# Eight layers in one kernel: register loads a step earlier, first batches in place, inverse sums through bf16 parts

**Profiler page.** The page is one execution under the profiler, slowest core; times in us unless marked ns, Lnnn a source line. Parts: engine busy times, 40 slices in busy tenths (PEclk is TensorE's granted clock), DMA queues, the critical chain, the costliest instruction groups (busy, mean ns, idle before and its releaser), DMA issues. The chain is left out here.

```text
span 1713.4 us, 33768 instructions
## 1 busy us (share of the span) xinstructions
PE 1259.4 (74%) x10348; PEld 857.4 (50%) x10348; DVE 1012.8 (59%) x3594; ACT 830.4 (48%) x2049; POOL 458.0 (27%) x721
## 2 busy tenths in 40 slices
PE   4999758888586499999995888857816755945376
PEld 3666524444475266666663444446713444833265
DVE  3666556676643577676673766665335865348453
ACT  2555325555363466666662455535625523634343
POOL 1111131111374111111113111126631324323542
PEclk9999959999599699999997889978967875967588
DMA  4000040000112400000000000001120001010012
GB/s 141 12 12 12 10 136 4 6 6 3 38 54 69 140 5 4 3 3 3 6 1 10 7 7 6 3 25 42 48 60 1 2 2 40 29 33 0 16 40 70
DMA packets 47909, 47.46 MB, mean 28 GB/s; under 512 B 6968, under 2 KB 40384, under 8 KB 47808
## 3 DMA queue, kind: packets, MB, share of 16 engines
q1 hardware_dynamic: 41664, 33.62, 6.4%
q0 software_dynamic: 6144, 12.60, 2.5%
HBM read 28.50 MB, written 11.53 MB: 23 GB/s over the span
## 5 line engine op out<-in xcount | busy, mean ns | idle before, releaser
L1146 ACT ACTIVATE lt_wts<-lt_psum_keys 128x768 f32<-128x768 f32 x128 | 104.2, 814 | 95.5 <-PE lt_psum_keys L985 95.5
L1261 DVE TENSOR_REDUCE lt_mx<-lt_psum_rows 128x2 f32<-128x256 f32 x136 | 57.2, 421 | 109.5 <-PE lt_psum_rows L985 109.2
L475 POOL DMA_INDIRECT rows_y<-e_acc,e_p_index x96 | 93.1, 970 | 96.6 <-DVE e_acc L506 83.1
L467 POOL DMA_INDIRECT e_xg<-rows_x,e_p_index x96 | 94.7, 986 | 90.6 <-DVE e_p_index L438 62.5
L1867 ACT ACTIVATE at_wts<-at_masked,at_nmax 128x128 f32<-128x128 f32 (+1 forms) x256 | 112.7, 449 | 0.4 <-DVE at_nmax L1947 0.4
L1448 PE MATMUL e_psum_bank<-e_xg,e_w 128*128 x624 | 94.1, 296 | 24.1 <-DVE e_hT L1545 12.8
L1955 DVE COPY at_wtsT<-at_psum_turned 128x384 f32<-128x384 f32 x128 | 65.3, 552 | 69.2 <-PE at_psum_turned L1709 69.2
L1448 PEld LDWEIGHTS e_psum_bank<-e_xg,e_w 128*128 128x128 f32 x624 | 80.1, 201 | 40.2 <-issue 40.2
L1858 ACT ACTIVATE at_sizes<-at_psum_bank 128x384 f32<-128x384 f32 x128 | 55.8, 488 | 91.7 <-PE at_psum_bank L1674 91.3
L506 DVE SCALAR_TENSOR_TENSOR e_acc<-e_psum_bank,e_p_mask,e_acc 128x128 f32 x124 | 43.5, 350 | 90.0 <-PE e_psum_bank L2543 57.1
L1262 DVE TENSOR_REDUCE lt_mx<-lt_psum_rows 128x2 f32<-128x512 f32 x136 | 92.4, 680 | 0.0
(11 more groups left out here) (448 smaller groups left out, 3512.0 us busy)
## 6 DMA issues: line engine op xcount, KB each, us to landing
e_acc<-rows_y SPq DMA_DIRECT2D x24, 256.0 KB, 4.0
rows_x<-e_xg SPq DMA_DIRECT2D x16, 256.0 KB, 2.3
lt_xin<-tokens SPq DMA_DIRECT2D x20, 128.0 KB, 2.0
e_W<-in_L_ffn_w SPq DMA_DIRECT2D x2, 1024.0 KB, 7.1
e_W<-in_L_ffn_W SPq DMA_DIRECT2D x1, 2048.0 KB
e_xg<-rows_x,e_p_index POOLq DMA_INDIRECT x96, 2.5
rows_y<-e_acc,e_p_index POOLq DMA_INDIRECT x96, 2.2
la_xin<-tokens SPq DMA_DIRECT2D x9, 128.0 KB, 2.0
```

What stands on the lines that cost most here:

```text
L467: self.nc.gpsimd.indirect_dma_start(self.xg[:, b, :], None, self.m.rows_x, at)\
L475: self.nc.gpsimd.indirect_dma_start(self.m.rows_y[0:self.places.K * ROWS_X, :], at, self.acc[:, b, :], None)\
L1146: nc.scalar.activation(wts[:, n % 4, :, :], key_unit[:, :, 0:3 * P], ACT.Exp, scale=float(DL) ** -0.5).then_inc(key_free.sem, 1)
L1261: nc.vector.tensor_reduce(mx[:, 0, two], unit[:, :, 0:P], AX.X, ALU.max)
```

**Old kernel.**

| | before |
|---|---|
| measured, median of 3 runs | 1717.14 us (1713.7 to 1717.89) |
| the profiled execution: its own time, its span | 1715.27 us, 1713.4 us |
| granted TensorE clock, mean | 0.857 |
| busy TensorE / weight load / VectorE / ScalarE / GpSimd | 1259.4 / 857.4 / 1012.8 / 830.4 / 458.0 us |

**Reference program.**

```python
# softmax attention: 8 batches of 256 tokens, 16 heads of 64
scores = jnp.einsum('bhqd,bhkd->bhqk', q, k) / np.sqrt(DK)
logits = jnp.where(causal, jnp.abs(scores), -jnp.inf)
w = jax.nn.softmax(logits, axis=-1)
o = jnp.einsum('bhqk,bhkd->bhqd', w, v)
return o @ Wo + bo
...
# experts, top 2
probs = jax.nn.softmax(t @ router_w, axis=-1)
vals, idx = jax.lax.top_k(probs, K)
...
hid = silu(t @ w1[e]) * (t @ w3[e]);  y_e = hid @ w2[e]
```

**Modification.** Three parts. (1) In the expert units the register loads of a unit are made one step earlier in each engine's list. (2) The first batch of four stages is read from the token tensor itself, instead of from a copy that a DMA makes; the first DMA still runs, and later batches are read from copies as before. (3) The inverse sums: GpSimd splits them to three bf16 parts (12 columns for each tile of tokens), TensorE turns them with a bf16 identity to 12 rows, ScalarE copies these to bf16, and TensorE multiplies them with a 0/1 matrix (`pick`) that adds the three parts and repeats each head's row on 64 partitions. ScalarE's copy to `inverse` and VectorE's product stay.

```diff
 # softmax attention, GpSimd
-                    pool.wait_ge(*rows_done(i, g - 1))
+                    pool.wait_ge(*parts_done(i, g - 1))
-                nc.gpsimd.tensor_copy(wide[:, g % 2], rtotal[:, :, 4 * g:4 * g + 4].unsqueeze(3).to_broadcast([P, TB, 4, DH]))\
-                  .then_inc(wide_ready.sem, 1)
+                own, part = rtotal[:, :, 4 * g:4 * g + 4], lambda k: parts[:, g % 2, :, k, :]
+                nc.gpsimd.tensor_copy(part(0), own).then_inc(part_steps.sem, 1)
+                pool.wait_ge(*part_steps(i, 3 * g + 1))
+                nc.gpsimd.tensor_tensor(rest[:, g % 2], own, part(0), ALU.subtract).then_inc(part_steps.sem, 1)
+                pool.wait_ge(*part_steps(i, 3 * g + 2))
+                nc.gpsimd.tensor_tensor(part(1), rest[:, g % 2], ones, ALU.mult).then_inc(part_steps.sem, 1)
+                pool.wait_ge(*part_steps(i, 3 * g + 3))
+                nc.gpsimd.tensor_tensor(part(2), rest[:, g % 2], part(1), ALU.subtract).then_inc(parts_ready.sem, 1)
...
 # softmax attention, TensorE
-            def totals(i, g, last_batch=False):
-                pe.wait_ge(*wide_ready(i, g + 1))
+            def parts_turn(i, g, last_batch=False):
+                pe.wait_ge(*parts_ready(i, g + 1))
...
+                for t in range(TB):
+                    last = nc.tensor.matmul(ps_r[0:12, t * P:(t + 1) * P], parts[:, g % 2, t].rearrange("p k h -> p (k h)"),
+                                            m.ident_bf[:], start=True, stop=True)
+                last.then_inc(parts_done.sem, 1)
+            def totals(i, g):
+                pe.wait_ge(*partsT_ready(i, g + 1))
                 for j in range(2):
-                    for t in range(TB):
-                        at = j * S + t * P
-                        last = nc.tensor.transpose(ps_r[:, at:at + P],
-                                                   wide[:, g % 2, t, 2 * j:2 * j + 2, :].rearrange("p h d -> p (h d)"), m.ident)
+                    last = nc.tensor.matmul(ps_r[:, j * S:(j + 1) * S], pick[:, j, :], partsT[:, g % 2, :],
+                                            start=True, stop=True)
                 last.then_inc(rows_done.sem, 1)
...
                     turn(i, n, end)
+                    if n in (2, 4, 6):
+                        parts_turn(i, n // 2 - 1, end)
+                    elif n == 0 and prev is not None:
+                        parts_turn(prev, 3)
                     if n:
                         values(i, n - 1)
...
 # softmax attention, ScalarE
             def inverse_rows(i, g):
+                act.wait_ge(*parts_done(i, g + 1))
+                nc.scalar.copy(partsT[:, g % 2, :], ps_r[0:12, 0:S]).then_inc(partsT_ready.sem, 1)
                 act.wait_ge(*rows_done(i, g + 1))
...
 # experts, TensorE (top 1 alike, with a lag of 1)
             def up(u):
-                rows = pe.value_load(places.at_block[0:1, u:u + 1], min_val=0, max_val=(NBK - 1) * P)
...
             def down(u):
-                expert = pe.value_load(places.at[0:1, u:u + 1], min_val=0, max_val=(E - 1) * F0)
...
                 if u < NU:
                     up(u)
+                where(u + 1)
+                whose(u - LAG)
                 if u >= LAG:
                     down(u - LAG)
...
 # experts, ScalarE: whose(u + 2) behind the activation of unit u, not ahead of the weight copy
                 nc.scalar.activation(silu[u % 2][:], ps_h[u % DEPTH][:, 0:F0], ACT.Silu).then_inc(silu_ready.sem, 1)
+                whose(u + 2)
...
 # experts, VectorE: the place of the accumulator ahead of the product hT
             for u in range(NU + LAG):
+                if u >= LAG:
+                    at = exchange.where(dve, u - LAG)
...
 # first batches: linear attention, both latent attentions, softmax attention
-                pe.wait_ge(*fetch.ready(f, 16))
                 if i is not None:
+                    pe.wait_ge(*fetch.ready(f, 16))
                     pe.wait_ge(*rows_ready(i, 1))
+                x = m.XN if i is None else fetch.xin
                 for t in range(TB):
-                    last = nc.tensor.transpose(ps_r[:, t * P:(t + 1) * P], fetch.xin[:, t, :], m.ident)
+                    last = nc.tensor.transpose(ps_r[:, t * P:(t + 1) * P], x[:, t, :], m.ident)
```

More of the change, by code:

```diff
@@ L172, in run @@
             m.loads[name].start(sp)
+        sp.wait_ge(*self.ready(0, 16))
         with sp.Fori(0, NT // self.tiles) as i:
@@ L496, in store_x, with where, add @@
             sp.dma_start(tokens[:, own, :], x[:, own, :]).then_inc(self.x_stored.sem, 16)
-    def add(self, dve, b, ps_y, y_done):
+    def where(self, dve, b):
+        return dve.value_load(self.places.at_block[0:1, b:b + 1], min_val=0, max_val=(self.places.NB - 1) * D)
+    def add(self, dve, b, at, ps_y, y_done):
         acc = self.acc[:].rearrange("p b d -> p (b d)")
-        at = dve.value_load(self.places.at_block[0:1, b:b + 1], min_val=0, max_val=(self.places.NB - 1) * D)
         dve.wait_ge(*y_done(b))
@@ L612, in _ @@
             m.loads["latent attention"].start(sp)
+            sp.wait_ge(*fetch.ready(0, 16))
             with sp.Fori(0, NB) as i:
@@ L627, in _, with turn @@
             last.then_inc(WvT_done.sem, 1)
-            def turn(i):
-                pe.wait_ge(*fetch.ready(i, 16))
+            def turn(i, x):
                 for t in range(TB):
-                    last = nc.tensor.transpose(ps_xT[:, t * P:(t + 1) * P], fetch.xin[:, t, :], m.ident)
+                    last = nc.tensor.transpose(ps_xT[:, t * P:(t + 1) * P], x[:, t, :], m.ident)
                 last.then_inc(xin_used.sem, 1)
-            turn(0)
+            turn(0, m.XN)
             pe.wait_ge(*WvT_ready(0))
@@ L705, in _ @@
                     last.then_inc(side_done.sem, 1)
-                turn(i + 1)
+                pe.wait_ge(*fetch.ready(i + 1, 16))
+                turn(i + 1, fetch.xin)
                 pe.wait_ge(*den_steps(i, 2))
@@ L931, in front_in @@
             def front_in(f):
-                pe.wait_ge(*fetch.ready(f, 16))
+                opening = isinstance(f, int) and f == 0
+                if not opening:
+                    pe.wait_ge(*fetch.ready(f, 16))
+                x = m.XN if opening else fetch.xin
                 for t in range(TB):
-                    last = nc.tensor.transpose(ps_xT[:, t * P:(t + 1) * P], fetch.xin[:, t, :], m.ident)
+                    last = nc.tensor.transpose(ps_xT[:, t * P:(t + 1) * P], x[:, t, :], m.ident)
                 last.then_inc(xin_used.sem, 1)
@@ L1222, in front_in @@
             def front_in(f):
-                dve.wait_ge(*fetch.ready(f, 16))
+                opening = isinstance(f, int) and f == 0
+                if not opening:
+                    dve.wait_ge(*fetch.ready(f, 16))
+                x = m.XN if opening else fetch.xin
                 for t in range(TB):
-                    nc.vector.tensor_tensor_reduce(sq[:, t, :], fetch.xin[:, t, :], fetch.xin[:, t, :], 1.0 / D, 0.0, ALU.mult,
+                    nc.vector.tensor_tensor_reduce(sq[:, t, :], x[:, t, :], x[:, t, :], 1.0 / D, 0.0, ALU.mult,
                                                    ALU.add, ms[:, t:t + 1]).then_inc(ms_ready.sem, 1)
@@ L1438, in _, with where, whose @@
             w2 = m.e2_W2[:].rearrange("f e c d -> f (e c d)")
+            rows, expert = {}, {}
+            def where(u):
+                if u < NU:
+                    rows[u] = pe.value_load(places.at_block[0:1, u:u + 1], min_val=0, max_val=(NBK - 1) * P)
+            def whose(u):
+                if 0 <= u < NU:
+                    expert[u] = pe.value_load(places.at[0:1, u:u + 1], min_val=0, max_val=(E - 1) * F0)
             def up(u):
-                rows = pe.value_load(places.at_block[0:1, u:u + 1], min_val=0, max_val=(NBK - 1) * P)
                 if u < NBK:
@@ L1448, in up @@
                     last = nc.tensor.matmul(ps_h[u % DEPTH][:, c * P:(c + 1) * P], w13[u % 2][:, c * P:(c + 1) * P],
-                                            tT[:, bass.ds(rows, P)], start=True, stop=True)
+                                            tT[:, bass.ds(rows[u], P)], start=True, stop=True)
                 last.then_inc(up_done.sem, 1)
             def down(u):
-                expert = pe.value_load(places.at[0:1, u:u + 1], min_val=0, max_val=(E - 1) * F0)
                 pe.wait_ge(*hT_ready(u))
@@ L1458, in down @@
                     last = nc.tensor.matmul(ps_y[u % 2][:, 0:D], hT[u % DEPTH][:, c * P:(c + 1) * P],
-                                            w2[:, bass.ds(expert + c * D, D)], start=c == 0, stop=c == C - 1)
+                                            w2[:, bass.ds(expert[u] + c * D, D)], start=c == 0, stop=c == C - 1)
                 last.then_inc(y_done.sem, 1)
@@ L1463, in _ @@
             pe.wait_ge(*places.units_ready(0))
+            where(0)
             norm_turn(0)
@@ L1491, in norm, with whose @@
                   .then_inc(tT_ready.sem, 1)
+            expert = {}
+            def whose(u):
```

(67 more changed lines are left out.)

**Effect.** Change in run time: +2.1%.

The changed kernel takes 1753.11 us (median of 4 runs, 1749.89 to 1760.3) against 1717.43 us before, in runs beside it: a ratio of 1.0211, 95% interval 1.0184 to 1.0237. It is slower by 35.7 us.

The account below looks back on a forecast made before the run. The prediction took TensorE, working through one fixed list, to set the pace in the softmax attention. It summed 1717 + 27 (inverse sums) - 8 (loads) - 6 (first batches) = 1730 us, range 1702 to 1752.

Parts of the forecast that it names:

- the cause in the attention: Softmax attention: TensorE stands at its second group of matmuls until ScalarE's copy, behind the next pair's exponentials, is done; plus 27 us.
- two gains that it set against the loss: Register loads moved in the experts with two choices, minus 8 us; first batch read in place at four stages, minus 6 us.
- the 27 of the sum: Softmax attention: 0.85 us kept for each of 32 groups of row sums, plus 27 us.
- the first step that failed: Softmax attention: of a 1.4 us shift of the projection about a third comes back, 0.85 us kept for each group.
- Its 0.37 us for the copy: Softmax attention: ScalarE's row-sum copy of 256 columns, starting at 735.00, takes 0.37 us.
- its estimate of 0.5 for what follows: Softmax attention: two handovers and two short matmuls after ScalarE's copy take an estimated 0.5 us.
- a third: Softmax attention: share of the 1.4 us shift expected back as later waits of TensorE for VectorE shrink.
- The warning that the gap may only move: Experts with two choices: two loads now stand in a row before the down matmuls, so part of the 0.31 us may move.
- second step that failed: Experts with two choices: removing the 0.31 us gap fully in 32 units of two stages gives 20 us; 8 counted.
- the third step that failed: Start of four stages: reading the first batch in place removes a 2.0 us transfer, 8 us at most, 6 counted.
- The prediction had seen the constant: Softmax attention: it now also waits for a small constant that GpSimd writes, so 6 of 8 us are counted.

**Why the prediction was wrong.**

The forecast was 1730 us, 13 us over the kernel before, with a range to 1752; measured were 1753.1 us, 35.7 us over. The direction and the cause in the attention were as forecast, the size was not, and two gains that it set against the loss were not there. Of the 23 us that the forecast was short, 9 lie in the attention (36.2 us for the 27 of the sum) and 14 in the two gains (8 for the loads, 6 for the first batches), of which about nothing was kept: with the sums put back, and both of these parts in, the kernel took 1714.6 us against 1716.5, with an interval from 6.5 us faster to 3.4 slower.

**The main cause of the loss is TensorE's wait for ScalarE in the new form of the inverse sums.** The new form puts a small ScalarE copy between two groups of matmuls, and in ScalarE's list that copy stands behind the exponentials of the next pair. In the trace of the changed kernel TensorE waits 34.8 us for it, 31 times, up to 1.2 us each. With the sums put back the kernel takes 1714.6 us, so nothing else in the change costs anything that can be measured. With the same instructions and only the copy moved ahead of the exponentials that wait is gone, and the kernel takes 1731.8 us: the place of the copy is worth 21.3 us, and the new form in itself about 15 us.

**How much of the stall comes back: the first step that failed.** The prediction read the place of the copy from the timeline of before and put the next projection 1.4 us later; the copy came exactly there (2.62 us behind the turn of the weights, as ScalarE's copy to `inverse` did before), and the projection 1.24 us later (3.34 us behind the turn instead of 2.10). Its 0.37 us for the copy and its estimate of 0.5 for what follows were measured as 0.34, and 0.38 from the copy's end at 749.99 to the projection. It then let 0.55 of the 1.4 us, which it called a third, come back in later waits and counted 0.85 us for a group, 27 us. That share is the term that failed. Over the last seven batches, 28 groups, the loss is 29.1 us (303.5 against 274.4), 1.04 us for a group, so that about 0.2 us of each shift came back; in the whole stage it is 36.2 us, of which 2.3 lie ahead of the first projection. Of the waits of TensorE before, only that for the values shrank, from 6.5 us (8 times, up to 0.9 us) to 1.8 us. VectorE, which makes the values, now had to wait for TensorE ahead of them (4.7 us, 8 times, against 1.1 us, twice, before), so there it had been behind with its own work. The 23 waits for the turned weights stayed at 8.0 us, in all seven kernels, and those for the queries at 5.3 to 5.4. The likely reading, which no run tests, is that these follow TensorE's own matmuls by a fixed time and move with it, so that only the 6.5 us for an engine with a backlog could come back, of which 4.7 did.

**What the new form does on TensorE: no gain.** With no wait between, the way from the turn to the projection takes 2.13 us instead of 2.10: 0.21 us for the turning of the parts, and 0.32 for the two matmuls that spread them, where the four transposes took 0.49. So there was never a saving on TensorE for the stall to be set against, and moving the copy does not make the change good: it leaves 1731.8 us against 1716.5 of before. Of that rest a small copy on ScalarE accounts for about 2.6 us (in seven of eight batches, in one execution with only such a copy added) and the wait for the constant at the start for 2.8; the other part was not isolated, and a little of it may be the first batch's lower granted clock in that trace (0.92 against 0.97).

**The loads in the expert units: counted as 8 us of gain, measured as none.** The warning that the gap may only move was right, and it moved whole: the up matmuls of the two top-2 stages took 78.0 and 78.3 us before, and 78.1 and 78.3 after. This second step that failed is the size of the gap and what closes it: 0.31 us of idle time was taken for the whole cost, and a place behind longer work for the cure. With the loads of a unit on either side of the down matmuls the period stayed at 2.02 us. With one of the two left out, and with it the register in the address of the up matmuls, it fell to 1.45 us, by 0.57 us. Read from start to start the rows of before had most of this: from the transpose to the up matmuls 0.58 us, and 0.10 with the load left out. So with two loads in a unit TensorE's own list of instructions set the pace, in whichever order they stood, and not its matmuls nor another engine: the two loads take 1.4 us of the 2.03 of a unit in the changed kernel's list (500.4 to 501.8), and the rest of it (501.8 to 502.5, to the next load) holds three waits of 0.05 us and three operations on register addresses of 0.04 to 0.06 us, with 0.1 us or less between. With one load the matmuls set it: 13 of them 0.11 us apart make the 1.45 us, and the load that is left doesn't show. Of the list the edit took 0.7 us for the load and 0.1 for the register address (L1468 at 500.3, the load behind it at 500.4), 0.8 in all; the unit gave back 0.57, where its matmuls leave no idle time. And with the load left out the stage kept little: 21.5 us fewer at TensorE became 8.0 at the last scatter, as GpSimd's 64 gathers and scatters, 1.28 us apart, come to bound it.

**The first batches in place: counted as 6 us of gain, about none kept.** This is the third step that failed. The transfer of 2.0 us did leave the start: TensorE turned its first tokens 1.6 us earlier in the first latent attention and 1.8 us earlier in the softmax attention. In the latent attention the next wait, for keys that GpSimd lays out behind its memsets, grew from 7.4 to 9.0 us, and GpSimd was as late as before (226.5 us both times). The second latent attention did the same: TensorE began 2.1 us sooner after the last sum of the stage before, and its wait for the keys grew from 6.6 to 9.2 us. In the softmax attention the wait of 2.8 us for the new constant took it: the first projection began at 579.58 instead of 579.09. The prediction had seen the constant but not the memsets, because it looked at what released the first instruction of a stage and not at what released the next ones.

**What to carry to other kernels.**

Before a short step of another engine is put between two groups of matmuls, read from the timeline when that engine gets to it in its own order: here 0.34 us of copy made TensorE wait 1.1 us at each of 31 places, and moving it ahead of longer work in the same list took the wait away, with 21.3 of the 35.7 us. Where register loads stand between short matmuls, count them for each round of work: here each took 0.7 us of TensorE's list, two made a unit of 2.02 to 2.03 us in any order, and one did not show at 1.45, so leave one out rather than move it. Read such a gap from start to start and not by the idle time. And look for the engine that bounds the stage next. For a gain at a stage's start follow the first three waits, not the first.

**What the runs showed of the hardware.**

- With one of two register loads of a unit left out, together with the register address that it served, TensorE's period fell by 0.57 us (2.02 to 1.45 us), while the trace showed only about 0.3 us of idle time. The load that was left did not show: the 13 matmuls of a unit ran 0.11 us apart. A register load was three records of TensorE's sequencer, 0.30, 0.15 and 0.02 us, and took 0.7 us of its list with the time between.
- GpSimd's indirect DMAs, issued in a row, started 1.28 us apart, 0.97 us each with 0.30 us between.
- Two bf16 matmuls over 12 rows with 256 columns held TensorE for 0.32 us, where four f32 transposes of 128x128 took 0.49 us; turning the 12 columns of two tiles of tokens took another 0.21 us.
- A copy of 12x256 from PSUM to bf16 took ScalarE 0.34 to 0.36 us, one of 128x256 from PSUM to f32 0.37 us: with 12 partitions it was 0.01 to 0.03 us shorter.
